# The combine stage of a four-stage kernel: a loop of Blocks against one Block over eight halves

### What does this kernel compute?

```python
x = L0_attn_x                                  # (4, 1024, 128) float32
xn = _layernorm(x, axis=-1)
s = _L0_attn_ref(xn, ...)                      # two Mamba scans, concatenated, + xn, then exact gelu
g = _silu(_L0_ffn_ref(xn, ...))                # masked attention; its last step is out @ W_proj + b_proj
x = x + s * g
xn = _layernorm(x, axis=-1)
s = _L1_attn_ref(xn, ...)                      # retention, two layers
g = _silu(_L1_ffn_ref(xn, ...))                # soft mixture of 64 experts
x = x + s * g
return x
```

### Which lines change?

The loop over batches and the Block of loads become one Block that is written out over eight halves of 512 columns. The order in which SyncE issues the loads is the same as before, and the engines wait for the first two of them (projection weight and bias) by semaphore and not by barrier. ScalarE does all four Gelus first and then the eight Silus. TensorE runs the projection of half j ahead of the transposes of half j-1, with four PSUM banks for the projections and three for the transposes. VectorE does, in step j, the product of half j, the sum and statistics of half j-1, and the normalization of half j-3, which is written straight to `r_tok`; GpSimd copies it from there to `xn_tok`. VectorE wrote both copies before, from a buffer of its own.

```diff
--- before.py
+++ after.py
@@ -1116,17 +1116,25 @@
 
 def phase_combine(nc, d, keep):
 
+
+
+
     K = keep
+    HT, J = NT // 2, 2 * B
     with ExitStack() as ctx:
         sb = lambda n, s, t=fp32: ctx.enter_context(nc.sbuf_tensor(n, s, t))
         ps = lambda n, s, t=fp32: ctx.enter_context(nc.psum_tensor(n, s, t))
         w_proj, b_proj = sb("d_wproj", [P, P]), sb("d_bproj", [P, 1])
-        gate, s0 = sb("d_gate", [P, L]), sb("d_s", [P, L])
-        xn_b = sb("d_xnb", [P, NT, P])
-        stats, mv, rstd = sb("d_stats", [P, NT, 6]), sb("d_mv", [P, NT, 2]), sb("d_rstd", [P, NT])
-        tmp, mhalf = sb("d_tmp", [P, NT]), sb("d_mhalf", [P, NT])
-        p_o, p_s = ps("d_po", [P, L]), ps("d_ps", [P, L])
-        S = Signals(nc, ctx, "d", "load proj gate act sg turn x1 stat aggr veps rstd normed keep half")
+        gate, s0 = sb("d_gate", [P, 3, HALF]), sb("d_s", [P, N])
+        stats, mv, rstd = sb("d_stats", [P, B * NT, 6]), sb("d_mv", [P, B * NT, 2]), sb("d_rstd", [P, B * NT])
+        veps, mhalf = sb("d_veps", [P, B * NT]), sb("d_mhalf", [P, HT])
+        p_o = [ps(f"d_po{i}", [P, HALF]) for i in range(4)]
+        p_s = [ps(f"d_ps{i}", [P, HALF]) for i in range(3)]
+        S = Signals(nc, ctx, "d", "load gelu proj gate sg turn x1 stat aggr veps rstd normed keep half")
+        cols = lambda j: slice(j * HALF, (j + 1) * HALF)
+        x_j = lambda j: K["x_tok"][:, j // 2, j % 2 * HT:j % 2 * HT + HT, :]
+        r_j = lambda j: K["r_tok"][:, j // 2, j % 2 * HT:j % 2 * HT + HT, :]
+        n_j = lambda j: K["xn_tok"][:, j // 2, j % 2 * HT:j % 2 * HT + HT, :]
         with nc.Block() as block:
             @block.sync
             def _(sp):
@@ -1137,77 +1145,76 @@
                 sp.dma_start(K["phi"][:, :], d["e_phi"].rearrange("c n p -> c (n p)")).then_inc(K["phi_in"], 16)
                 sp.wait_ge(S["load"], 32)
 
+            @block.tensor
+            def _(pe):
+                pe.wait_ge(S["load"], 32)
+                for j in range(J + 1):
+                    if j < J:
+                        if j >= 4:
+                            pe.wait_ge(S["gate"], j - 3)
+                        pe.matmul(p_o[j % 4][:, :], w_proj[:, :], K["at_T"][:, cols(j)], start=True, stop=True).then_inc(S["proj"], 1)
+                    if j >= 1:
+                        i = j - 1
+                        pe.wait_ge(S["sg"], i + 1)
+                        if i >= 3:
+                            pe.wait_ge(S["x1"], i - 2)
+                        for t in range(HT):
+                            mm = pe.transpose(p_s[i % 3][:, t * P:(t + 1) * P], gate[:, i % 3, t * P:(t + 1) * P], K["ident"][:, :])
+                        mm.then_inc(S["turn"], 1)
+
+            @block.scalar
+            def _(ac):
+                for b in range(B):
+                    ac.activation(s0[:, b * L:(b + 1) * L], K["mo_T"][:, b * L:(b + 1) * L], ACT.Gelu).then_inc(S["gelu"], 1)
+                ac.wait_ge(S["load"], 32)
+                for j in range(J):
+                    ac.wait_ge(S["proj"], j + 1)
+                    if j >= 3:
+                        ac.wait_ge(S["turn"], j - 2)
+                    ac.activation(gate[:, j % 3, :], p_o[j % 4][:, :], ACT.Silu, bias=b_proj[:, 0:1]).then_inc(S["gate"], 1)
+
+            @block.vector
+            def _(ve):
+                ve.memset(mhalf[:, :], -0.5).then_inc(S["half"], 1)
+                for j in range(J + 3):
+                    if j < J:
+                        ve.wait_ge(S["gelu"], j // 2 + 1)
+                        ve.wait_ge(S["gate"], j + 1)
+                        ve.tensor_tensor(gate[:, j % 3, :], gate[:, j % 3, :], s0[:, cols(j)], ALU.mult).then_inc(S["sg"], 1)
+                    if 1 <= j <= J:
+                        i = j - 1
+                        ve.wait_ge(S["turn"], i + 1)
+                        ve.tensor_tensor(x_j(i), p_s[i % 3][:, :].rearrange("p (t c) -> p t c", c=P), x_j(i), ALU.add).then_inc(S["x1"], 1)
+                        ve.wait_ge(S["x1"], i + 1)
+                        for t in range(HT):
+                            ve.bn_stats(stats[:, HT * i + t, :], x_j(i)[:, t, :]).then_inc(S["stat"], 1)
+                        ve.wait_ge(S["stat"], HT * (i + 1))
+                        for t in range(HT):
+                            ve.bn_aggr(mv[:, HT * i + t, :], stats[:, HT * i + t, :]).then_inc(S["aggr"], 1)
+                    if j >= 3:
+                        i = j - 3
+                        ve.wait_ge(S["rstd"], i + 1)
+                        ve.wait_ge(S["proj"], i + 1)
+                        ve.wait_ge(S["gelu"], i // 2 + 1)
+                        for t in range(HT):
+                            ve.tensor_scalar(r_j(i)[:, t, :], x_j(i)[:, t, :], mv[:, HT * i + t, 0:1], rstd[:, HT * i + t:HT * i + t + 1],
+                                             ALU.subtract, ALU.mult).then_inc(S["normed"], 1)
+
             @block.gpsimd
             def _(po):
-                po.memset(mhalf[:, :], -0.5).then_inc(S["half"], 1)
+                po.wait_ge(S["half"], 1)
+                for j in range(J + 2):
+                    if j < J:
+                        of = slice(HT * j, HT * j + HT)
+                        po.wait_ge(S["aggr"], HT * (j + 1))
+                        nc.gpsimd.tensor_scalar(veps[:, of], mv[:, of, 1], EPS, None, ALU.add).then_inc(S["veps"], 1)
+                        po.wait_ge(S["veps"], j + 1)
+                        nc.gpsimd.tensor_tensor(rstd[:, of], veps[:, of], mhalf[:, :], ALU.pow).then_inc(S["rstd"], 1)
+                    if j >= 2:
+                        i = j - 2
+                        po.wait_ge(S["normed"], HT * (i + 1))
+                        nc.gpsimd.tensor_copy(n_j(i), r_j(i)).then_inc(S["keep"], 1)
         S.clear()
-        with nc.Fori(0, B) as b:
-            with nc.Block() as block:
-                x_b = flat(K["x_tok"][:, bass.ds(b, 1), :, :])
-                r_b = flat(K["r_tok"][:, bass.ds(b, 1), :, :])
-
-
-                x_f = x_b.rearrange("p t c -> p (t c)")
-                HT = NT // 2
-                half = [slice(h * HALF, (h + 1) * HALF) for h in range(2)]
-                of_half = [range(h * HT, (h + 1) * HT) for h in range(2)]
-                xn_out = flat(K["xn_tok"][:, bass.ds(b, 1), :, :])
-
-                @block.tensor
-                def _(pe):
-                    for h in range(2):
-                        pe.matmul(p_o[:, half[h]], w_proj[:, :], K["at_T"][:, bass.ds(b * L + h * HALF, HALF)],
-                                  start=True, stop=True).then_inc(S["proj"], 1)
-                    for h in range(2):
-                        pe.wait_ge(S["sg"], h + 1)
-                        for t in of_half[h]:
-                            mm = pe.transpose(p_s[:, t * P:(t + 1) * P], gate[:, t * P:(t + 1) * P], K["ident"][:, :])
-                        mm.then_inc(S["turn"], 1)
-
-                @block.scalar
-                def _(ac):
-                    ac.activation(s0[:, :], K["mo_T"][:, bass.ds(b * L, L)], ACT.Gelu).then_inc(S["act"], 1)
-                    for h in range(2):
-                        ac.wait_ge(S["proj"], h + 1)
-                        ac.activation(gate[:, half[h]], p_o[:, half[h]], ACT.Silu, bias=b_proj[:, 0:1]).then_inc(S["gate"], 1)
-
-                @block.vector
-                def _(ve):
-                    ve.wait_ge(S["act"], 1)
-                    for h in range(2):
-                        ve.wait_ge(S["gate"], h + 1)
-                        ve.tensor_tensor(gate[:, half[h]], gate[:, half[h]], s0[:, half[h]], ALU.mult).then_inc(S["sg"], 1)
-                    for h in range(2):
-                        ve.wait_ge(S["turn"], h + 1)
-                        ve.tensor_tensor(x_f[:, half[h]], p_s[:, half[h]], x_f[:, half[h]], ALU.add).then_inc(S["x1"], 1)
-                        ve.wait_ge(S["x1"], h + 1)
-                        for t in of_half[h]:
-                            ve.bn_stats(stats[:, t, :], x_b[:, t, :]).then_inc(S["stat"], 1)
-                        ve.wait_ge(S["stat"], HT * (h + 1))
-                        for t in of_half[h]:
-                            ve.bn_aggr(mv[:, t, :], stats[:, t, :]).then_inc(S["aggr"], 1)
-                    for h in range(2):
-                        ve.wait_ge(S["aggr"], HT * (h + 1))
-                        ve.wait_ge(S["rstd"], h + 1)
-                        for t in of_half[h]:
-                            ve.tensor_scalar(xn_b[:, t, :], x_b[:, t, :], mv[:, t, 0:1], rstd[:, t:t + 1], ALU.subtract, ALU.mult)\
-                              .then_inc(S["normed"], 1)
-                    for h in range(2):
-                        of = slice(h * HT, (h + 1) * HT)
-                        ve.wait_ge(S["normed"], HT * (h + 1))
-                        ve.tensor_copy(r_b[:, of, :], xn_b[:, of, :]).then_inc(S["keep"], 1)
-                        ve.tensor_copy(xn_out[:, of, :], xn_b[:, of, :]).then_inc(S["keep"], 1)
-
-                @block.gpsimd
```

(9 more changed lines are left out.)

### What does the profiler show before the change?

The page is one execution under the profiler, slowest core; times in us unless marked ns, Lnnn a source line. Parts: engine busy times, 40 slices in busy tenths (PEclk is TensorE's granted clock), DMA queues, the critical chain, the costliest instruction groups (busy, mean ns, idle before and its releaser), DMA issues. The chain is left out here.

```text
span 2803.0 us, 38116 instructions
## 1 busy us (share of the span) xinstructions
PE 2211.9 (79%) x13669; PEld 1068.3 (38%) x13700; DVE 1827.8 (65%) x2280; ACT 1516.5 (54%) x2200; POOL 869.0 (31%) x689
## 2 busy tenths in 40 slices
PE   2437888888622999999999982599998688869998
PEld 1312333333200222222222221366665466646666
DVE  3518888888833888888888822776755599960111
ACT  2435454545200777777777782255554599963333
POOL 2216666666620000000000000333322388860000
PEclk8668999889955999999999995799999899989999
DMA  3223333333313111121121002000000300000000
GB/s 106 105 86 107 122 122 122 122 115 122 112 40 96 31 65 51 37 75 47 39 82 33 12 1 75 1 1 1 2 2 1 75 1 1 1 1 5 8 9 12
DMA packets 70971, 143.32 MB, mean 51 GB/s; under 512 B 28128, under 2 KB 37128, under 8 KB 67208
## 3 DMA queue, kind: packets, MB, share of 16 engines
q1 hardware_dynamic: 70792, 140.97, 15.4%
HBM read 122.51 MB, written 17.99 MB: 50 GB/s over the span
## 5 line engine op out<-in xcount | busy, mean ns | idle before, releaser
L680 ACT ACTIVATE b_probs<-b_score 128x512 f32<-128x512 f32 x1056 | 556.5, 603 | 333.2 <-PE b_score L619 319.1
L710 DVE TENSOR_REDUCE b_mpart<-b_small 128x2 f32<-128x1024 f32 x512 | 603.5, 1221 | 197.5 <-PE b_small L595 196.3
L1105 POOL TENSOR_TENSOR m_hc<-m_hs,m_crow 128x1024 f32<-128x1024 f32 x128 | 300.2, 2351 | 176.8 <-PE m_y L987 143.0
L619 PE MATMUL b_score<-b_q,b_k 77*128 77x512 bf16 x1024 | 319.8, 387 | 44.5 <-DMA b_qx<-b_mparts 40.6
L1074 DVE TENSOR_TENSOR_SCAN m_hs<-m_da,m_bb 128x1024 f32<-128x1024 f32 x128 | 292.7, 2287 | 44.5 <-POOL m_hc L1105 41.5
L987 PE MATMUL m_y<-m_hc,ident 128*128 128x512 f32 x512 | 276.4, 670 | 12.6 <-POOL m_hc L1105 12.5
L595 PE MATMUL b_small<-b_km,b_qm 50*128 50x512 bf16 x1024 | 208.5, 405 | 57.5 <-DMA b_qm<-q_mask 38.5
L1026 ACT ACTIVATE m_da<-m_dt,m_aneg 128x1024 f32<-128x1024 f32 x128 | 144.2, 1144 | 132.6 <-DVE m_hs L1074 131.9
L759 POOL CAST b_mparts<-b_mrow 33x128 bf16<-33x128 f32 x16 | 4.5, 283 | 612.6 <-DVE b_mrow L722 612.6
L595 PEld LDWEIGHTS b_small<-b_km,b_qm 50*128 50x128 bf16 x1024 | 49.3, 93 | 360.5 <-issue 245.2
L1683 PE MATMUL e_l<-phi,xn_T 128*128 128x256 f32 x512 | 129.9, 398 | 62.0 <-DVE e_e L1722 48.0
(11 more groups left out here) (280 smaller groups left out, 3699.3 us busy)
## 6 DMA issues: line engine op xcount, KB each, us to landing
m_crow<-bc_rows SPq DMA_DIRECT2D x128, 512.0 KB, 3.6
b_k<-k_parts SPq DMA_DIRECT2D x48, 192.0 KB
b_q<-q_parts SPq DMA_DIRECT2D x144, 64.0 KB
v_tiles<-a_vb SPq DMA_DIRECT2D x4, 2048.0 KB, 6.4
b_v<-v_tiles SPq DMA_DIRECT2D x2, 2048.0 KB, 10.9
xn_T<-v_tiles SPq DMA_DIRECT2D x2, 2048.0 KB, 8.3
q_parts<-a_spq SPq DMA_DIRECT2D x4, 768.0 KB, 3.9
k_parts<-a_spk SPq DMA_DIRECT2D x4, 768.0 KB, 5.3
```

Of the source, the lines that this page charges most:

```text
L619: mm = pe.matmul(out[:, :], kb[g][0:ROWS, j, t * P:(t + 1) * P], qb[g][0:ROWS, j, h * HALF:(h + 1) * HALF], start=True, stop=True)
L680: ac.activation(probs[:, m % 8, :], score[m % 3][:, :], ACT.Exp).then_inc(S["score_read"], 1)
L710: ve.tensor_reduce(mpart[:, s2, i:i + NT + 1:NT, h], src[:, :].rearrange("p (i n) -> p i n", i=2), AX.X, ALU.max).then_inc(S["small_read"], 1)
L1105: nc.gpsimd.tensor_tensor(hc[:, k % 2, :], hs[:, k % 2, :], c_row[:, k % RING, :], ALU.mult).then_inc(S["hc"], 1)
```

### How long did it take before?

| | |
|---|---|
| time, median of 3 runs | 2800.87 us (2800.44 to 2802.32) |
| profiled execution | 2804.8 us, its span 2803.0 us |
| attention's last instruction ends | 1686.9 us |
| SyncE issues the first, the last load of the stage's first Block | 1688.2, 1714.3 us |
| first, last work of the loop over batches | 1715.97, 1776.2 us |
| retention's first instruction | 1777.27 us |
| Gelu, 128x1024; Silu, 128x512 | 1.06; 0.68 us each |
| table load of ScalarE | 1.28 us each, 8 in the stage |
| layer norm's power of -0.5 on GpSimd, 128x4 | 1.03 us each |
| retention from 1800 to 2100 us | PE busy 96% or more from 1850 on, granted clock 0.97 to 1.00 |
| granted clock in the combine stage | 0.50 to 0.63 |

### What did the forecast say?

Order, not an engine, bounds the stage; first product at 1695.8, plus 27.3 VectorE work, 2.5 waits, 1 copy, 1.1 barrier: retention at about 1727.7, 49.6 us earlier. Less 1 for contention and new code, 48.5: 2752 us, range 2745 to 2762.

### Faster or slower?

Change in run time: -1.7%.

The changed kernel takes 2753.83 us (median of 4 runs, 2747.34 to 2756.23) against 2800.65 us before (2797.67 to 2802.32): a ratio of 0.9825, 95% interval 0.9812 to 0.9839, or 46.8 us less. The profiled execution took 2751.79 us, its span is 2750.0 us.

What follows compares the result with a forecast made beforehand.

Steps and rivals of the forecast that it cites:

- The prediction's first step: Start of the stage between attention and retention: no compute until 1715.9, as the first Block ends only after SyncE's every load issue.
- The prediction's second step: The stage after its first product at 1695.8: VectorE sets the pace, with 27.3 us of work.
- VectorE's work: VectorE in the stage after the change: 34.06 us busy less both kinds of copies, 3.4 each, is 27.3 us.
- The allowance of 2.5 us for waits: Added to the stage for waits inside VectorE's chain and the first transposes: 2.5 us.
- The last copy and the barrier: End of the stage, before retention: 1 us for the last copy on GpSimd, 1.1 us for the barrier.
- the lead-in: From Gelu table load to first product: 4.5 us, 7.6 with three more Gelus, so the first product comes at 1695.8.
- The last microsecond: Taken back from the stage's 49.6 us gain: 1 us for GpSimd's copies contending with VectorE and new code, leaving 48.5.
- The rival of the prediction: Retention's PE granted about 0.83 of its clock after the denser stage, costing some 60 us: 2812 us; slower given 0.02.

### Why was the prediction right?

**What the stage lost before was order, and about half of it was SyncE's issue.** The prediction's first step was that nothing computed for 27.7 us, because the first Block ended only when SyncE had issued every load of the later stages. With the loads put back into a Block of their own in front of the eight halves, and nothing else changed, the time from attention's last activation to retention (91.4 us before the change, 41.5 after it, 49.9 less) rose from 41.5 to 68.4 us, by 26.9, and the kernel took 2779.0 us against 2753.8. With the later stages' loads issued inside the old batches' Blocks, and the rest of the change left out, the old 91.4 us became 65.5, by 25.9 less, and the kernel took 2779.0 us, where the kernel before took 2801.8 beside it. Of these 25.9 us, 24.4 lie ahead of the first batch; 1.5 lie in the loop over batches, which had to be written out for this and was a hardware loop before. So this half is 24.4 to 26.9 us. It is the issue that cost: SyncE needs 26.6 us to issue the loads (1688.2 to 1714.8), and the eight halves take 39.1 us without the loads beside them and 39.2 with them. In the changed kernel the last issue, at 1714.18 us, falls in the middle of the halves and holds nobody. The Trainium skill's page "DMA: Bandwidth & Descriptors", section "Rules for kernel authors", tells one to issue the DMA early and to wait on its semaphore late; this case agrees, by the 24.4 to 26.9 us. Here the wait that came too early was the barrier at the end of the Block, which waited for every issue in it.

**The other half, 23.0 to 25.5 of the 49.9 us, came with the pipelining: no restart of every batch, and less work on VectorE.** The prediction's second step was that VectorE would set the pace from the first product on. It does: successive halves are 3.52 us apart, with VectorE busy for 3.45 of them and no wait, and with the copy moved back to VectorE they are 3.98 us apart and the stage is 2.3 us longer. Before, VectorE sat idle for 27.2 of the 61.3 us of the loop, 5.7 of them at each of the three changes of batch. The first of these, in the kernel before:

```profile
1729.46 0.42 DVE L1199 COPY mo_T<-d_xnb 128x512 f32 x1
1731.08 1.28 ACT L1169 ACT_TABLE_LOAD   x1 [10.17 <-PEq L95]
...
1732.37 1.06 ACT L1169 ACTIVATE d_s<-mo_T 128x1024 f32 x1
...
1733.44 1.28 ACT L1172 ACT_TABLE_LOAD   x1
1734.74 1.26 ACT L1172 ACTIVATE d_gate<-d_po,d_bproj 128x512 f32<-128x512 f32 x2
1735.54 1.29 DVE L1179 TENSOR_TENSOR d_gate<-d_gate,d_s 128x512 f32<-128x512 f32 x2 [5.66 <-ACT d_gate L1172]
```

These are the barrier, then table load, Gelu, table load and first Silu in series, while no older half was left to work on. In the single Block it idles for 10.5 of 39.1 us, 7.2 of them before the first product. Its busy time fell from 34.06 to 28.65 us with the sixteen copies. So of the 22.2 us by which 61.3 exceeds 39.1, 16.8 are idling and 5.4 are copies. Eight of the copies went to GpSimd, which is the part that gave 2.3 us when it was undone; the other eight are gone, as the normalization writes its target directly, and were not tried alone.

**The terms of the sum.** The first product was put at 1695.8 us and came at 1695.36. VectorE's work was put at 27.3 us and was 28.6: the term subtracted 3.4 + 3.4 us as the sum of the copies' durations, but copies of 0.42 us start 0.33 us apart and overlap, so that they filled only 5.4 us of the busy time. This step was off by 1.3 us. The allowance of 2.5 us for waits was too large in turn: two waits of 0.61 and 0.49 us at the start of the pipeline are all that VectorE had between its first product and its last normalization. Retention was put at 1727.7 and started at 1727.22. The last copy and the barrier were put at 1 and 1.1 us and took 0.67 and 0.95. That the sum hit within 0.5 us is in part luck, since the errors cancelled: 0.4 too much for the lead-in, 1.3 too little for the work, about 0.9 too much for waits (1.1 us of waits and 0.5 of small gaps came), and 0.5 too much for the end. The last microsecond, taken back for contention between GpSimd's copies and VectorE, and for new code, had no counterpart in the stage: product, statistics and normalization last 0.68, 0.87 and 1.08 us beside the copies, as before.

**From the stage to the whole.** The stage's interval shrank by 49.9 us, the medians differ by 46.8 and the two profiled spans by 53.0. The prediction had 48.5 less, 2752 us for the whole, where 2753.83 was measured. The ratio's interval spans 45.1 to 52.7 us: the stage's 49.9 lies in it, and the spans' 53.0 just outside, since it compares one execution with one, and the profiled one was 4.2 us above its median before (2804.8 against 2800.65) and 2.0 below it after. The 3.1 us between the stage's gain and that of the medians is less than the 8.9 us by which the changed kernel's own four runs differ, and nothing here assigns it. The 3 us between the stage's gain and that of the spans lie outside the stage. In the changed kernel's profiled run the time from retention's start to the end was 1022.8 us, in every other run of this study it was 1025.5 to 1028.0, the changed kernel with a Gelu per batch among them at 1025.5. Two of these 3 us sit at the start of the last stage. Windows of 15 us there, in the kernel before and then in the changed one (PE, PEld, DVE, ACT, POOL busy, granted clock, DMA share, GB/s):

```profile
2510.00:2525.00 15.00, 10.39 (x132) 7.02 (x134) 4.03 (x9) 0.03 (x1) 0.18 (x1) 0.50 0.01 3
```

```profile
2460.00:2475.00 15.00, 10.32 (x141) 6.45 (x142) 4.03 (x9) 1.79 (x3) 0.55 (x1) 0.78 0.01 3
```

TensorE was granted 0.50 of its clock (1.2 GHz) through the first window and 0.78 on average, both levels mixed, in the second. From the first expert matmul to the first logit it took 10.1 us before and 8.1 us in this run. It took 10.1 us in the traces of all five other kernels too, among them the two that keep the single Block and differ from the changed kernel only in the order of the Gelus or in the copies. So these 2 us of the span's 53.0 go with a clock that rose earlier in one run, and nothing ties them to the change. The Trainium skill, "TensorE: Matmul & The Clock Gate", section "What's actually happening", says that the number of slow matmuls at a start varies from run to run; these traces agree, with 8.1 us once and 10.1 six times for the same work.

**The rival of the prediction**, retention slowed by a granted clock of about 0.83 after the denser stage, for a time of 2812 us, did not occur. The 0.83 was an assumption for which the prediction gave no row. From 1850 to 2050 us the changed kernel's TensorE was busy for 191.97 of 200 us at a granted clock of 1.00; in the kernel before, the same stretch of retention, 1900 to 2100 us, has 191.98 us at 1.00.

**What the prediction did not say and the runs showed: in the single Block the six table loads fewer gave nothing.** The change takes them from eight to two. In the single Block, with eight of them again, the time from attention's last activation to retention was 41.4 us against 41.5. In the old loop, each batch has two table loads and a Gelu in series before its first product; with these taken out of the loop and the Gelus done in the first Block, the loop went from 59.8 to 55.3 us, but the first Block grew by 2.8 us, so that 1.7 us were left. How much of this is the table loads and how much the Gelus, which moved with them, was not tried apart. The Trainium skill, "ScalarE: Activation LUTs", section "Rules for kernel authors", says to group functions by table set; the loop of Blocks agrees (4.5 us, with the Gelus' share in it), the pipelined Block shows no gain from it (0.05 us), since ScalarE has 3.5 us a half and uses about 2.5 with the table loads in.

What stays open is how the 23.0 to 25.5 us divide between the barriers themselves, the chain that each of them restarts, the hardware loop and the copies that are gone. A version with barriers but no chain to restart was not tried.

### What carries over to other kernels?

Look for stretches in which every compute engine is idle while one queue issues: a Block that ends in a barrier waits for the issue of loads that the stage itself does not read, here 41 of 43 issues and nearly all of 26.6 us; put them into a Block with work, behind that work's own loads. Then, for a loop of Blocks, read the pace engine's wait at the head of each round (5.7 us here, three times) and price the single pipelined Block as the lead-in once plus that engine's busy time; take the busy time of the windows, not the sum of durations, since short neighbours overlap. Operations that cost time at the head of a round can be free inside a pipeline while their engine has room, as ScalarE's six table loads here: see which engine is the pace before moving them.

### What did the runs show of the hardware?

- A table load can stand behind a wait that only the activation needs. In the changed kernel with a Gelu per batch, ScalarE was idle for 2.33 us until the first projection was done, then loaded the Silu table for 1.28 us, then ran the Silu. In the old loop with the Gelus done in the first Block, the same load ran at the start of the first batch's Block (1694.95 us), and the wait for the projection, 0.84 us, came behind it. What decides between the two orders was not tried.
- Between the last Gelu and the first Silu of the changed kernel only the load of 1.28 us is seen (1693.27, the Silu at 1694.57). The Trainium skill's "ScalarE: Activation LUTs", section "What ACT_TABLE_LOAD costs", gives 1283 ns for the load, which these traces agree with, and 2.66 us for a whole switch. Here the whole switch, from the end of the last Gelu to the start of the first Silu, took 1.32 us.
- SyncE issued most loads about 0.5 us apart, but the second layer's WK and WV took 2.78 and 2.85 us each in the kernel before, and 2.74 and 2.85 in the changed one, against 0.58 for the first layer's. When the same issues were spread over the batches they took 0.58 and 0.57 us (0.58 and 0.71 with the Gelus in the first Block as well). What held them in the dense sequence was not tried; it is hidden in the changed kernel.
